# First attention: scores and keyed scores interleaved by head pair instead of by whole unit

### What is the reference?

```python
# layer 0: D = 256, H = 16 heads of HD = 16, INNER = 1024
x = layer_norm(hidden_states, ln1_w, ln1_b)
q = (x @ q_w + q_b).reshape(B, LQ, H, HD).transpose(0, 2, 1, 3)
k = (encoder_hidden_states @ k_w + k_b).reshape(B, LK, H, HD).transpose(0, 2, 1, 3)
v = (encoder_hidden_states @ v_w + v_b).reshape(B, LK, H, HD).transpose(0, 2, 1, 3)
scores = jnp.einsum('bhqd,bhkd->bhqk', q, k) * scale
scores = jnp.where(mask, scores, mask_value)
attn = jax.nn.softmax(scores, axis=-1)
out = jnp.einsum('bhqk,bhkd->bhqd', attn, v)
hidden = out.transpose(0, 2, 1, 3).reshape(B, LQ, D) @ cproj_w + cproj_b + hidden_states
y = gelu(layer_norm(hidden, ln2_w, ln2_b) @ fc_w + fc_b) @ proj_w + proj_b
x = hidden + y
# layer 1 (not shown): two more attentions with 16 heads of 128 and a learned extra key, then an MLP
```

### What was edited?

`scores0` and `keyed0` are replaced by blocks that hold one pair of heads of the one and the other pair of the other. In step n the first block has the scores of unit n+1 for heads 0 and 1 beside the keyed scores of unit n-1 for heads 2 and 3; the second block, where the keyed scores were, has the scores of n+1 for heads 2 and 3 beside the keyed scores of n for heads 0 and 1. Maxima and exponentials are taken a pair at a time, in two instructions each. On TensorE the turning of the maxima (`shifts0`) moves from behind the keyed scores to behind the first block. On DVE the statistics, the copies of values and the first sums of the MLP move behind the maxima of the second pair, `attended` and `first_norm_lo` of the second norm ahead of them, `queries_shifted` to the start of the step, and `context_lo(2)` and `(3)` from step 1 to the ends of steps 2 and 3.

```diff
@@ -788,12 +788,13 @@
                     nc.scalar.activation(dst[:, slot, :], halves(k)[:, part, :], ACT.Identity,
                                          bias=col(name, u % NGROUP)).then_inc(A0.kq_hi, 1)
 
-            def exps0(u):
-
-                act.wait_ge(A0.keyed, u + 1)
+            def exps0(u, pair):
+
+                two = slice(2 * pair, 2 * pair + 2)
+                act.wait_ge(A0.keyed, 2 * u + pair + 1)
                 if u >= E_SLOTS:
                     act.wait_ge(A0.pv, u - E_SLOTS + 1)
-                nc.scalar.activation(e0[:, u % E_SLOTS, :, :], rows4, ACT.Exp).then_inc(A0.exp, 1)
+                nc.scalar.activation(e0[:, u % E_SLOTS, two, :], rows4[:, two, :], ACT.Exp).then_inc(A0.exp, 1)
 
             def slots_out(u):
 
@@ -855,6 +856,8 @@
             first_hi_part(ROUND_L0, 6)
             context_hi(1)
             for n in range(STEPS):
+                if 0 < n < NU:
+                    exps0(n - 1, 1)
                 if n + 2 < NU:
                     kq0_hi(n + 2)
                 if n == 1:
@@ -865,7 +868,9 @@
                 if (b := begun(n, 7)) is not None:
                     first_norm(1, b)
                 if n < NU:
-                    exps0(n)
+                    exps0(n, 0)
+                if n == NU - 1:
+                    exps0(n, 1)
                 if 0 < n < NU:
                     slots_out(n - 1)
                 if (b := begun(n, 5)) is not None:
@@ -1163,14 +1168,19 @@
             def shift_rows(u, k):
                 return shift[:, u % 2, :, :].rearrange("p c (j w) -> p c j w", w=SLOT)[:, :, :, k]
 
-            def tops(u):
-
-                dve.wait_ge(A0.score, u + 1)
+            def tops(u, pair):
+
+                two = slice(2 * pair, 2 * pair + 2)
+                dve.wait_ge(A0.score, 2 * u + pair + 1)
                 if u >= 2:
                     dve.wait_ge(A0.turned, u - 1)
-                nc.vector.tensor_reduce(shift_rows(u, SHIFT), rows4.rearrange("p j (c k) -> p c j k", c=QC), AX.X, ALU.max,
+                nc.vector.tensor_reduce(shift_rows(u, SHIFT)[:, :, two],
+                                        rows4[:, two, :].rearrange("p j (c k) -> p c j k", c=QC), AX.X, ALU.max,
                                         negate=True).then_inc(A0.top, 1)
-                dve.wait_ge(A0.top, u + 1)
+
+            def shifts(u):
+
+                dve.wait_ge(A0.top, 2 * (u + 1))
                 nc.vector.tensor_copy(shift_hi[:, u % 2, :, :], shift_rows(u, SHIFT)).then_inc(A0.top_hi, 1)
                 dve.wait_ge(A0.top_hi, u + 1)
                 nc.vector.tensor_tensor(shift_rows(u, SHIFT + 1), shift_rows(u, SHIFT),
@@ -1284,39 +1294,42 @@
             dve.wait_ge(slots_cleared, 2)
             kq0_lo(0)
             values0(0, 0)
-            tops(0)
+            for pair in range(2):
+                tops(0, pair)
+            shifts(0)
             kq0_lo(1)
             queries_shifted(0)
             values0(0, 1)
             context_lo(1)
             for n in range(STEPS):
                 if n + 1 < NU:
-                    tops(n + 1)
+                    tops(n + 1, 0)
+                if 0 < n < NU:
+                    queries_shifted(n)
                 if 1 < n < NU:
                     contexts0(n - 2)
                 if n + 2 < NU:
                     kq0_lo(n + 2)
-                if n == 1:
-                    context_lo(2)
-                    context_lo(3)
-                if (b := later(n, -4)) is not None:
-                    dve.wait_ge(x_loaded[b], 16)
-                    statistics(0, b)
                 if n == NU:
                     break
+                if (b := begun(n, 6)) is not None:
+                    attended(b)
+                if (b := begun(n, 7)) is not None:
+                    first_norm_lo(1, b)
+                if n + 1 < NU:
+                    tops(n + 1, 1)
+                    shifts(n + 1)
+                if (b := begun(n, 6)) is not None:
+                    statistics(1, b)
                 if (b := begun(n, 8)) is not None:
                     second_added(b, 0)
                 if (b := begun(n, 9)) is not None:
                     statistics(2, b)
                 if (b := later(n, -3)) is not None:
                     values0(b, 0)
-                if (b := begun(n, 6)) is not None:
-                    attended(b)
-                    statistics(1, b)
-                if (b := begun(n, 7)) is not None:
-                    first_norm_lo(1, b)
-                if n + 1 < NU:
-                    queries_shifted(n + 1)
+                if (b := later(n, -4)) is not None:
+                    dve.wait_ge(x_loaded[b], 16)
+                    statistics(0, b)
                 if (b := begun(n, 5)) is not None:
                     context0_lo(b)
                 if (b := later(n, -4)) is not None:
@@ -1334,6 +1347,8 @@
                         contexts0(n - 1)
                     for i in range(NB_FC1):
                         gelu_hi(b, i)
+                if n in (2, 3):
+                    context_lo(n)
                 if (b := begun(n, 8)) is not None:
                     second_added(b, 1)
             last = B - 1
@@ -1591,30 +1606,61 @@
             def head_rows(j):
                 return slice(j * SLOT, (j + 1) * SLOT)
 
-            def scores0(u):
-
-                slot = u % 3
-                pe.wait_ge(A0.kq_lo, 2 * (u + 1))
-                if u >= 2:
-                    pe.wait_ge(A0.exp, u - 1)
+            def score_rows(u, c, n, j):
+
+                q, k = ((q0_hi, k0_hi), (q0_hi, k0_lo), (q0_lo, k0_hi))[n]
+                return pe.matmul(rows4[:, j, c * S:(c + 1) * S], q[head_rows(j), u % 3, c * P:(c + 1) * P],
+                                 k[head_rows(j), u % 3, :], start=n == 0, stop=n == 2)
+
+            def keyed_rows(u, kc, n, j):
+
+                k, q = ((k0_hi, q0_hi), (k0_hi, q0_lo), (k0_lo, q0_hi))[n]
+                return pe.matmul(rows4[:, j, kc * S:(kc + 1) * S], k[head_rows(j), u % 3, kc * P:(kc + 1) * P],
+                                 q[head_rows(j), u % 3, :], start=n == 0, stop=n == 2)
+
+            def first_scores():
+
+                pe.wait_ge(A0.kq_lo, 2)
                 for c in range(QC):
-                    for n, (q, k) in enumerate(((q0_hi, k0_hi), (q0_hi, k0_lo), (q0_lo, k0_hi))):
+                    for n in range(3):
                         for j in HEADS:
-                            last = pe.matmul(rows4[:, j, c * S:(c + 1) * S], q[head_rows(j), slot, c * P:(c + 1) * P],
-                                             k[head_rows(j), slot, :], start=n == 0, stop=n == 2)
+                            last = score_rows(0, c, n, j)
+                            if (c, n, j) == (QC - 1, 2, 1):
+                                last.then_inc(A0.score, 1)
                 last.then_inc(A0.score, 1)
 
-            def keyed0(u):
-
-                slot = u % 3
+            def paired(s, t, pair):
+
+                if s is not None:
+                    pe.wait_ge(A0.kq_lo, 2 * (s + 1))
+                    if s >= 2:
+                        pe.wait_ge(A0.exp, 2 * (s - 2) + pair + 1)
+                if t is not None:
+                    pe.wait_ge(A0.shifted, t + 1)
+                    pe.wait_ge(A0.top, 2 * (t + 1) + 1 - pair + 1)
+                for c in range(QC):
+                    for n in range(3):
+                        for j in HEADS:
+                            ends = (c, n, j % 2) == (QC - 1, 2, 1)
+                            if j // 2 == pair and s is not None:
+                                last = score_rows(s, c, n, j)
+                                if ends:
+                                    last.then_inc(A0.score, 1)
+                            elif j // 2 != pair and t is not None:
+                                last = keyed_rows(t, c, n, j)
+                                if ends:
+                                    last.then_inc(A0.keyed, 1)
+
+            def last_keyed(u):
+
                 pe.wait_ge(A0.shifted, u + 1)
-                pe.wait_ge(A0.top, min(u + 2, NU))
+                pe.wait_ge(A0.exp, 2 * u)
                 for kc in range(QC):
-                    for n, (k, q) in enumerate(((k0_hi, q0_hi), (k0_hi, q0_lo), (k0_lo, q0_hi))):
+                    for n in range(3):
                         for j in HEADS:
-                            last = pe.matmul(rows4[:, j, kc * S:(kc + 1) * S],
-                                             k[head_rows(j), slot, kc * P:(kc + 1) * P], q[head_rows(j), slot, :],
-                                             start=n == 0, stop=n == 2)
+                            last = keyed_rows(u, kc, n, j)
+                            if (kc, n, j) == (QC - 1, 2, 1):
+                                last.then_inc(A0.keyed, 1)
                 last.then_inc(A0.keyed, 1)
 
             def shifts0(u):
@@ -1627,7 +1673,7 @@
             def contexts0(u):
 
                 b, g = divmod(u, NGROUP)
```

(18 more changed lines are left out.)

### What does the profiler show before the change?

The page is one execution under the profiler, slowest core; times in us unless marked ns, Lnnn a source line. Parts: engine busy times, 40 slices in busy tenths (PEclk is TensorE's granted clock), DMA queues, the critical chain, the costliest instruction groups (busy, mean ns, idle before and its releaser), DMA issues.

```text
span 865.2 us, 18224 instructions
## 1 busy us (share of the span) xinstructions
PE 811.1 (94%) x6128; PEld 726.4 (84%) x6128; DVE 599.4 (69%) x1169; ACT 534.3 (62%) x1235; POOL 375.5 (43%) x607
## 2 busy tenths in 40 slices
PE   5789988978899999999999899999999999998998
PEld 4567777767799999999999798999999999997798
DVE  6777776464777767677677777776676776777764
ACT  4566464644676767667666676767676676666631
POOL 4362231744453445335445654553454344436430
PEclk9999999999999999999999999999999999999999
DMA  5520001100010101001030100110020001001000
GB/s 172 204 91 2 2 2 38 50 2 0 14 37 26 33 18 51 24 12 47 14 111 13 50 24 14 38 49 27 13 62 13 24 16 45 26 23 40 1 25 25
DMA packets 18073, 31.89 MB, mean 37 GB/s; under 512 B 2513, under 2 KB 6098, under 8 KB 17746
## 3 DMA queue, kind: packets, MB, share of 16 engines
q1 hardware_dynamic: 17138, 26.77, 10.0%
q10 hardware_dynamic: 864, 4.19, 1.3%
HBM read 29.91 MB, written 1.05 MB: 36 GB/s over the span
## 4 chain that ended last, share of the span: by engine, by line
PE 77%; DVE 10%; ACT 4%; issue 4%; SPq 2%; DMA 1%; POOL 1%; DVEq 0%; ACTq 0%; POOLq 0%
PE ps_proj L1490 15%; PE ps_proj L1491 15%; PE ps_proj L1492 15%; PE ps_trans L1515 6%; PE ps_score L1490 4%; PE ps_score L1492 4%; PE ps_score L1491 4%; PE ps_ctx L1490 3%; PE ps_ctx L1491 3%; PE ps_ctx L1492 3%; DVE shift L1171 2%; DMA w_raw<-in_weights 1%; DVE xn L1042 1%; PE ps_score L1615 1%; SPq L502 1%
## 5 line engine op out<-in xcount | busy, mean ns | idle before, releaser
L554 POOL TENSOR_SCALAR probs<-probs,rden 128x257 f32<-128x257 f32 x256 | 120.7, 486 | 314.8 <-DVE rden L1070 314.1
L961 ACT ACTIVATE pt_hi<-ps_trans 128x512 fp32r<-128x512 f32 x128 | 76.7, 599 | 71.8 <-PE ps_trans L1515 71.3
L740 ACT ACTIVATE probs<-ps_score,nmax 128x257 f32<-128x257 f32 x256 | 118.4, 472 | 0.9 <-issue 0.8
L1432 DVE TENSOR_TENSOR pt_lo<-ps_trans,pt_hi 128x512 fp32r<-128x512 f32 x128 | 88.3, 690 | 37.7 <-ACT pt_hi L961 36.5
L525 POOL TENSOR_TENSOR w_lo<-w_raw,w_hi 128x512 fp32r<-128x512 f32 x72 | 97.3, 1357 | 19.0 <-ACT w_hi L701 19.0
L1257 DVE SCALAR_TENSOR_TENSOR qt_lo<-ps_proj,cols,qt_hi 128x512 fp32r<-128x512 f32 x64 | 48.1, 751 | 58.0 <-ACT qt_hi L836 58.0
L1064 DVE TENSOR_REDUCE nmax<-ps_score 128x2 f32<-128x514 f32 x128 | 86.7, 678 | 0.2 <-PE ps_score L1492 0.2
L1257 DVE SCALAR_TENSOR_TENSOR kt_lo<-ps_proj,cols,kt_hi 128x512 fp32r<-128x512 f32 x64 | 48.0, 751 | 54.7 <-ACT kt_hi L836 54.6
L1490 PE MATMUL ps_proj<-ht_hi,w_lo 128*128 128x512 f32 (+1 forms) x192 | 80.3, 418 | 5.0 <-DVE ht_lo L1058 3.2
L836 ACT ACTIVATE qt_hi<-ps_proj,cols 128x512 fp32r<-128x512 f32 x64 | 44.1, 690 | 58.4 <-PE ps_proj L1492 52.5
L836 ACT ACTIVATE kt_hi<-ps_proj,cols 128x512 fp32r<-128x512 f32 x64 | 44.1, 690 | 54.8 <-PE ps_proj L1492 53.6
(11 more groups left out here) (197 smaller groups left out, 2554.6 us busy)
## 6 DMA issues: line engine op xcount, KB each, us to landing
w_raw<-in_weights SPq DMA_DIRECT2D x86, 256.0 KB, 2.7
x_sb<-in_x SPq DMA_DIRECT2D x4, 256.0 KB, 3.3
ct_raw<-in_ctxt SPq DMA_DIRECT2D x4, 256.0 KB, 3.6
vrow<-in_vrows ACTq DMA_DIRECT2D x1, 1024.0 KB, 4.9
vtmp<-in_vrows ACTq DMA_DIRECT2D x1, 1024.0 KB, 7.8
vrow<-in_vrows ACTq DMA_DIRECT2D x1, 768.0 KB, 3.6
xn<-in_vrows ACTq DMA_DIRECT2D x1, 768.0 KB, 5.8
rows<-in_rows SPq DMA_DIRECT2D x1, 640.0 KB, 5.8
```

The source lines that it names most:

```text
L554: last = nc.gpsimd.tensor_scalar(e, e, rden[:, slot, c:c + 1], 1.0, ALU.mult, ALU.mult)
L740: last = nc.scalar.activation(probs[:, slot, c, 0:KEYS1], score_banks(n, KEYS1)[:, c, :], ACT.Exp, bias=nmax[:, slot, c:c + 1], accum_out= ...
L961: nc.scalar.activation(pt_hi[:, n % 2, :], ps_trans[:, :], ACT.Copy).then_inc(A1.pt_hi, 1)
L1432: nc.vector.tensor_tensor(pt_lo[:, n % 2, :], ps_trans[:, :], pt_hi[:, n % 2, :].bitcast(f32), ALU.subtract).then_inc(A1.pt_lo, 1)
```

### How fast was the old version?

| | |
|---|---|
| timed runs | 868.29, 863.98, 866.69 us; median 866.69 us |
| profiled execution | 866.99 us; its span in the profile 865.2 us |
| granted TensorE clock, mean of the span | 0.994 of full |
| TensorE (PE) busy | 811.1 us, 94% of the span |
| VectorE (DVE) busy | 599.4 us, 69% |
| ScalarE (ACT) busy | 534.3 us, 62% |
| GpSimd (POOL) busy | 375.5 us, 43% |
| keyed scores, first and last start | 22.3 and 154.0 us |

### Faster or slower?

Slower: a run takes 0.94% more time than it did.

| | kernel before | changed kernel |
|---|---|---|
| timed beside each other, median of four | 865.50 us | 876.15 us |
| ratio, 95% interval | | 1.0094 (1.0072 to 1.0115) |
| span of the profiled execution | 865.2 us | 874.7 us |
| granted TensorE clock, mean | 0.994 | 0.982 |
| PE busy | 811.1 us | 818.1 us |

The kernel became slower by 0.9%; 861.5 us had been forecast. The ratio is not the quotient of the two medians of four executions, which is 1.0123; the kernel before, timed again beside the experiments, took 867.87 us in the median of 26 executions, and 876.15 is 1.0095 of that. The text goes by the ratios. TensorE is busy 7 us longer with the same 6128 matmuls, which points at the clock before any wait is looked at.

What follows compares the result with a forecast made beforehand. TensorE was taken to bound the kernel, also in the first attention. Second-block waits -6.5, first-block waits -0.6, an added matmul block +0.9 and value copies +1 made -5.2 us, or 861.5 us, range 857 to 867.

Steps and rivals of the forecast that it cites:

- The banks' chain of scores, maxima, keyed scores and exponentials: First attention's four score banks: TensorE waits 7.5 us for maxima and 5.6 us for exponentials, 13.1 us; halved instructions shorten this.
- The wait ahead of the second block: First attention, ahead of the keyed scores: TensorE's wait for maxima falls from 7.5 to about 1 us, -6.5 us.
- Ahead of the first block: First attention: 5.6 us of waits for exponentials become about 5 us for maxima, about 1 in each of four or five steps.
- Value copies that hold a projection bank: Value copies on DVE come later and hold a projection bank that TensorE needs: 1 us added.
- The strongest way to the slower side: DVE's order holds the first block 1.5 us in most of 16 steps: 20 us against 12 saved, 873 us; slower: chance 0.13.

### Why was the prediction wrong?

The forecast was 861.5 us, 5 us faster; the kernel took 876.15 us, 0.94% slower. The main cause of the measured outcome is one meeting of two engines near 65 us. Through the change, DVE's tiny cast and difference of the maxima fall into 4.64 us of GpSimd sums over the value rows; they took 2.06 and 2.27 us instead of 0.17 each. The copy of the values, which now stands directly behind them, held a projection bank meanwhile, TensorE waited 4.49 us, and then ran at half clock. With GpSimd's sums cut to 16 columns the changed kernel took 869.20 us, 1.0013 of the kernel before instead of 1.0094, about 7 of 8 us by the ratios and 5.5 us in the stretch around the meeting; the same cut in the kernel before gave 0.9995. A second cause is one half exponential that the change put behind a wait for weights on ACT, which gave TensorE a wait of 4.79 us; the stretch around it took 4.5 us longer than in the kernel before. With that exponential moved ahead of the weight splits as well, the ratio was 0.9992, and the loss was gone. The losses in single places, 12.0 us up to the last batch's MLP, are more than the total because the steps between them became 3.5 us faster.

- *The banks' chain of scores, maxima, keyed scores and exponentials costs TensorE 13 us, and halving the pieces shortens it.* Right in mechanism, and too high in size. Half the maxima took 1.22 us (1.2 forecast), half an exponential 1.02 (1.0 forecast), and with both causes taken away unit 15 started 3.0 us earlier than in the kernel before (one execution of each) and the spans ended 0.6 us apart, where the forecast counted on 5.2.
- *The wait ahead of the second block falls from 7.5 to about 1 us.* Wrong. The wait for maxima there did fall, to 0.5 us. But 2.9 us of waits for the shifted queries and one of 4.79 us for an exponential took its place, so that 8.2 us of waits stood there in all. That exponential is the half that the change moved to the start of the next step, where ACT reaches it only after a 4.25 us wait for weights. I had taken its duration from the profile but not its new place in ACT's queue. The kernel before waited 3.84 us for the same weights, with its exponential issued ahead of them. Moving the half ahead of the weights gave 872.87 us, 0.22% less, within the noise: 3.25 us of wait came back at the next block, since the next keys, and the second maxima behind them on DVE, wait for the same weights.
- *Ahead of the first block about 5 us of waits for maxima stay.* Right: 4.9 us in all.
- *Value copies that hold a projection bank cost 1 us.* This is the step that failed most: 5.8 us of waits in the trace, 4.49 us of them in one. With that copy alone put ahead of the second maxima the kernel took 869.84 us (ratio 1.0037), and TensorE still waited 2.83 us for the slow difference. The sum had kept the durations of the kernel before. Its own trace held the warning: the difference of the maxima took 1.21 us once, while GpSimd worked on the weights, and 0.17 us as a rule.
- *Not in the sum at all: the clock.* Behind the three longest new waits (4.79, 4.49 and 1.64 us) the granted clock was 0.50, 0.57 and 0.51 over the next 4 to 6 us, which is 1.2 instead of 2.4 GHz for most of them. Useless matmuls inside those waits kept it at 1.00, and the kernel took 871.08 us (ratio 1.0036): about 5 us of the loss were the clock, though the waits for the other engines were no shorter than before.
- *The strongest way to the slower side, 873 us, by 1.5 us at the first block in most steps.* Right side, wrong way: the ordinary steps became a little faster (1.5 us over the seven units from 8 to 15), and the loss came in three places. That this figure lay only 3 us off is luck. Its own terms, 20 us lost against 12 saved, make 874.7 us and not 873.

The Trainium skill, "SBUF — State Buffer", section "SBUF: two separate sides", says that DVE and GpSimd share one pair of ports under an exclusive lock, held for a whole instruction, which a DVE instruction in a 2-port mode needs, and one with two SBUF inputs while GpSimd reads SBUF. The traces agree: the cast ended at 67.62 us and the difference at 69.93, with the two sums (65.26 to 69.90, two of about 2.3 us), and DVE's low parts, which read PSUM, kept their 0.47 us in the kernel before while the sums ran. The difference has two SBUF inputs. That the cast, with one, ran in a 2-port mode is not shown by any trace here; that it was held is.

The Trainium skill, "TensorE: Matmul & The Clock Gate", section "What's actually happening", calls the throttled clock the default, which activity releases. The run with the waits filled agrees: 0.72 became 1.00 from 36 to 48 us.

What stays open: I did not try to take away the third wait, of 1.64 us, which comes in the last step, where statistics now stand behind the second maxima; that this order makes the wait is argued and not shown. How the work in pairs would do with none of the three is not known; without the first two it drew level (0.9992, 0.9973 to 1.0011). How much of the 0.94% the exponential behind the weights makes up is known from traces only (2.2 us from unit 4 to 5 when it alone was moved, 4.0 us when GpSimd's sums were cut too, a part of both being the clock).

### What carries over to other kernels?

When work is reordered on an in-order engine, list for each moved instruction what now stands ahead of it that waits for something outside the loop (a DMA of weights) and what stands behind it that holds a shared buffer; the durations alone do not show either. Look in the trace for the longest case of each small SBUF-only DVE instruction: here every cast and difference of the maxima that took several times its median ended with an instruction of GpSimd, and a shift of a few us made such a meeting worse. And price a single long wait of TensorE at more than its length, since here three of them cost about another 5 us in clock.

### What did the runs show of the hardware?

An instruction of 8 elements in each partition took up to 2.27 us in the changed kernel, thirteen times its usual 0.17, while GpSimd worked on SBUF, and ended with GpSimd's instruction each time. A wait of only 1.64 us, with thin work before it (TensorE busy 1.86 of the 4 us from 156 to 160 us, the wait included), was followed by about 6 us at half clock; two waits of 0.88 and 0.69 us in the same place of the kernel before were not, with TensorE busy 3.95 us of the 6 from 150 to 156 us at a clock of 1.00. A wait of 3.25 us was followed by a clock of 0.72 over 6 us in one run, and one of 2.73 us in another run left it at 1.00. And 82 matmuls added for nothing made a kernel about 5 us faster (0.58%).
